# Turning part of the attention weights by VectorE squares and DMA instead of TensorE transposes

**Trace summary.** The page is one execution under the profiler, slowest core; times in us unless marked ns, Lnnn a source line. Parts: engine busy times, 40 slices in busy tenths (PEclk is TensorE's granted clock), DMA queues, the critical chain, the costliest instruction groups (busy, mean ns, idle before and its releaser), DMA issues.

```text
span 785.8 us, 12506 instructions
## 1 busy us (share of the span) xinstructions
PE 751.3 (96%) x4249; PEld 557.6 (71%) x4249; DVE 480.2 (61%) x1201; ACT 449.6 (57%) x1004; POOL 396.5 (50%) x336
## 2 busy tenths in 40 slices
PE   7869999999999999999999999999999999989696
PEld 3458686868777776868686878778686868675585
DVE  1556474757666565747475666656574757567765
ACT  2447566556566575655656665656565656554433
POOL 1244655646463636465564646363656546450361
PEclk9979999999999999999999999999999999999999
DMA  8323512020120203030201102020203010100002
GB/s 294 90 78 124 180 30 92 25 83 25 34 76 28 87 22 94 15 99 17 88 28 45 59 28 88 28 88 21 95 15 94 21 58 27 40 20 29 1 2 107
DMA packets 22592, 48.59 MB, mean 62 GB/s; under 512 B 4864, under 2 KB 5760, under 8 KB 22272
## 3 DMA queue, kind: packets, MB, share of 16 engines
q1 hardware_dynamic: 22528, 47.78, 19.4%
HBM read 35.83 MB, written 2.23 MB: 48 GB/s over the span
## 4 chain that ended last, share of the span: by engine, by line
PE 90%; DVE 5%; ACT 2%; DMA 1%; issue 1%; SPq 0%; POOL 0%; ACTq 0%; DVEq 0%
PE bank_ps L527 17%; PE bank_ps L518 16%; PE bank_ps L503 10%; PE bank_ps L507 9%; PE bank_ps L505 9%; PE bank_ps L550 4%; PE bank_ps L552 4%; PE bank_ps L551 4%; PE bank_ps L468 2%; PE bank_ps L536 2%; PE bank_ps L484 2%; PE bank_ps L486 2%; PE bank_ps L487 2%; PE bank_ps L485 2%; PE bank_ps L488 2%; PE bank_ps L641 1%
## 5 line engine op out<-in xcount | busy, mean ns | idle before, releaser
L1054 DVE CUSTOM_DVE_ANT_0 bank_ps<-bank_ps,maskrow 128x128 f32<-128x128 f32 (+7 forms) x256 | 195.8, 765 | 196.2 <-PE bank_ps L507 195.9
L805 ACT ACTIVATE probs_sb<-bank_ps,low_col 128x128 f32<-128x128 f32 (+7 forms) x256 | 190.0, 742 | 113.9 <-DVE low_col L1054 109.6
L794 ACT ACTIVATE turned<-bank_ps 128x512 f32<-128x512 f32 (+1 forms) x192 | 104.4, 544 | 147.1 <-PE bank_ps L518 145.0
L518 PE MATMUL bank_ps<-id,probs_sb 128*128 128x128 f32 x1152 | 169.2, 274 | 0.2 <-ACT probs_sb L805 0.2
L518 PEld LDWEIGHTS bank_ps<-id,probs_sb 128*128 128x128 f32 x1152 | 138.7, 141 | 14.2 <-ACT probs_sb L805 0.5
L527 PE MATMUL bank_ps<-turned,values 128*64 128x512 f32 (+3 forms) x768 | 141.1, 496 | 0.0
L954 POOL TENSOR_TENSOR q_lo<-raw,q_hi 128x512 fp32r<-128x512 f32 x62 | 79.8, 1287 | 116.1 <-ACT q_hi L768 113.9
L503 PE MATMUL bank_ps<-key_hi,q_hi 128*128 128x512 f32 (+5 forms) x384 | 118.5, 363 | 9.9 <-DMA key_lo<-key_lo 6.6
L503 PEld LDWEIGHTS bank_ps<-key_hi,q_hi 128*128 128x128 f32 x384 | 70.9, 190 | 61.0 <-ACT probs_sb L805 24.6
L507 PE MATMUL bank_ps<-key_hi,q_lo 128*128 128x512 f32 (+5 forms) x384 | 110.8, 343 | 0.0
L505 PE MATMUL bank_ps<-key_lo,q_hi 128*128 128x512 f32 (+5 forms) x384 | 110.7, 342 | 0.0
(11 more groups left out here) (153 smaller groups left out, 962.0 us busy)
## 6 DMA issues: line engine op xcount, KB each, us to landing
qw_sb<-in_qw SPq DMA_DIRECT2D x16, 576.0 KB, 5.5
ow_sb<-in_ow SPq DMA_DIRECT2D x16, 576.0 KB, 4.7
swp<-raw SPq DMA_DIRECT2D x128, 64.0 KB, 2.0
att<-inv_rows SPq DMA_DIRECT2D x64, 128.0 KB, 2.9
y<-in_x SPq DMA_DIRECT2D x1, 2048.0 KB, 9.2
out<-turned SPq DMA_DIRECT2D x8, 256.0 KB, 2.0
turned<-in_xT SPq DMA_DIRECT2D x4, 256.0 KB, 4.4
cos_sin<-in_tables SPq DMA_DIRECT2D x1, 1024.0 KB, 9.7
```

The lines of the kernel that those rows point to most:

```text
L518: mm = pe.transpose(o[:, (j - 4 * c) * P:(j - 4 * c + 1) * P], probs(unit)[:, j * P:(j + 1) * P], id32[:, :])
L794: act.activation(turned(unit, 0), o[:, 0:n * P].rearrange("p (j q) -> p j q", j=n), ACT.Copy).then_inc(act_freed, 1)
L805: act.activation(by_piece(probs(u), u), score_ps(u), ACT.Exp, scale=-1.0, bias=low_col[:, u:u + 1], accum_out=sum_col[:, u // 8, column(u) ...
L1054: dve.tensor_tensor_reduce(out=o, in0=o, in1=by_piece(maskrow[:, S - width(u):], u), scale=-SCALE, scalar=BIG, op0=ALU.add, op1=ALU.min, a ...
```

**Old kernel.**

| | before |
|---|---|
| median of 3 runs | 789.06 us (787.2 to 790.03) |
| the profiled execution's own time | 787.56 us |
| its span | 785.8 us |
| TensorE busy | 751.3 us (96%) |
| VectorE busy | 480.2 us (61%) |
| ScalarE busy | 449.6 us (57%) |
| GpSimd busy | 396.5 us (50%) |
| DMA queue 1, share of 16 engines | 19.4% (47.78 MB) |
| share of TensorE in the chain that ended last | 90% |
| of this, L518 (the transposes) | 16% |
| granted TensorE clock, mean of the span | 0.992 of full speed |

**Reference program.**

```python
q_lat = jnp.einsum('bhsd,hdr->bhsr', q_nope, wuk)
scores = jnp.einsum('bhsr,btr->bhst', q_lat, c_kv) + jnp.einsum('bhsd,btd->bhst', q_rope, k_rope[:, 0])
scores = scores / jnp.sqrt(jnp.float32(DN + DR))
scores = jnp.where(causal, scores, jnp.finfo(scores.dtype).min)
probs = jax.nn.softmax(scores, axis=-1)
out_lat = jnp.einsum('bhst,btr->bhsr', probs, c_kv)
out = jnp.einsum('bhsr,hdr->bhsd', out_lat, wuv)
...
return out @ w_out
```

**Modification.** The second half of a pair's slots runs its query blocks in the order 7, 6, 5, 4. Blocks 6 and 7 (4 of the 16 units of a pair, 30 of its 72 transposes) are no longer turned by TensorE. ScalarE writes their exponentials to `far_sb` with the 128 keys of a block split in four groups of 32; VectorE transposes them in place in squares of 32x32; then each of the 16 squares' groups (a, b) belongs on partitions 32 b: twelve DMAs for each query block move the groups with a != b, and four ScalarE copies move those with a = b. `turned1` has a new layout, and `attend`'s second half reads it in runs of 32 elements. `attend`, `output`, `query` and the steps that hang on them move to other slots. The last stage's weights are loaded in the last pair, to places that are then free.

```diff
 def block_of(u):
-    return u // 2
+    return u // 2 if u < T else UNITS - 5 - u // 2
+
+def far(u):
+    return block_of(u) >= 6
...
-        probs_sb = sb("probs_sb", [P, 4, S])
+        probs_sb = sb("probs_sb", [P, 4, 6 * P])
+        far_sb = sb("far_sb", [P, 4, 4, 8 * 32])
-        turned1 = sb("turned1", [P, 2, 8, BANK])
+        turned1 = sb("turned1", [P, 2, 4, 4, 8 * 32])
...
+        def far_probs(u):
+            return far_sb[:, u - T, :, 0:32 * (block_of(u) + 1)]
+
+        def far_group(batch, a, b):
+            return far_sb[32 * a:32 * a + 32, 2 * batch:2 * batch + 2, b, 0:32 * (8 - batch)]
+
+        def far_home(batch, a, b):
+            return turned1[32 * b:32 * b + 32, :, 3 - batch, a, 0:32 * (8 - batch)]
...
+            def move_far(n, batch):          # SyncE
+                sp.wait_ge(far_turned, 4 * n + 2 * batch + 2)
+                if n >= 1:
+                    sp.wait_ge(att_done, 2 * n)
+                for a in range(4):
+                    for b in range(4):
+                        if a != b:
+                            sp.dma_start(far_home(batch, a, b), far_group(batch, a, b)).then_inc(far_moved[batch], 16)
...
             for g in range(PAIRS):
                 turn_query(g, 1, 0)
                 turn_query(g, 1, 1)
...
                 if g >= 1:
+                    move_far(g - 1, 1)
                     write_inverse(g - 1, 1)
                     read_inverse(g - 1, 1)
...
                 write_inverse(g, 0)
                 read_inverse(g, 0)
+                move_far(g, 0)
...
             def turn(g, u):                  # TensorE
                 pair, unit = turned_in(g, u)
-                if pair < 0:
+                if pair < 0 or far(unit):
                     return
...
-                        src = turned1[:, h, j, s:] if c else turned0[:, h, j, s:]
+                        src = turned1[:, h, s // P:, :, 32 * j:32 * j + 32] if c else turned0[:, h, j, s:]
...
+                for batch in range(2):       # start_attend1
+                    pe.wait_ge(far_moved[batch], 12 * UNF * (n + 1))
+                pe.wait_ge(far_kept, 8 * (n + 1))
...
                 if u == 3 and old:           # fillers
+                    output(g - 1, 0, g)
+                if u == 4 and old:
+                    output(g - 1, 1, g)
+                if u == 5 and old:
                     start_attend1(g - 1, g)
                     attend(g - 1, 1, 0, 2)
-                if u == 4 and old:
+                if u == 6 and old:
                     attend(g - 1, 1, 2, 4)
-                if u == 5 and old:
+                if u == 7 and old:
                     attend(g - 1, 1, 4, 8)
-                if u == 6 and nxt:
+                if u == 8 and old:
+                    output(g - 1, 2, g)
+                if u == 9 and nxt:
                     query(g + 1, 0, 0, g)
-                if u == 7 and nxt:
+                if u == 10 and nxt:
                     query(g + 1, 0, 1, g)
...
-                if u == 12:
+                if u == 11:
                     start_attend0(g, g)
                     attend(g, 0, 0, 2)
-                if u == 13:
+                if u == 12:
                     attend(g, 0, 2, 4)
+                if u == 12 and old:
+                    output(g - 1, 3, g)
...
             def exponentials(g, u):          # ScalarE
+                if far(u):
+                    o = far_probs(u).rearrange("p b (j q) -> p j b q", q=32)
+                    scores = score_ps(u).rearrange("p (j b q) -> p j b q", b=4, q=32)
...
+            def keep_far(n, batch, groups):
+                act.wait_ge(far_turned, 4 * n + 2 * batch + 2)
+                if n >= 1:
+                    act.wait_ge(att_done, 2 * n)
+                for a in groups:
+                    act.activation(far_home(batch, a, a), far_group(batch, a, a), ACT.Copy).then_inc(far_kept, 1)
...
+                if u == 2 and old:           # ScalarE's extras
+                    keep_far(g - 1, 1, (0, 1))
+                if u == 3 and old:
+                    keep_far(g - 1, 1, (2, 3))
...
-                if u == 11 and nxt:
+                if u == 13 and nxt:
                     round_query(g + 1, 0, 0)
-                if u == 13 and nxt:
+                if u == 13:
+                    keep_far(g, 0, (0, 1))
+                if u == 14:
+                    keep_far(g, 0, (2, 3))
+                if u == 15 and nxt:
                     round_query(g + 1, 0, 1)
+                if u == 15:
+                    round_attended(g, 0)
...
+            def turn_far(n, u):              # VectorE
+                dve.wait_ge(exped, UNITS * n + u + 1)
+                dve.transpose(far_probs(u), far_probs(u)).then_inc(far_turned, 1)
...
+                if u in (0, 1) and old:      # VectorE's extras
+                    turn_far(g - 1, u + 10)
+                if u in (11, 12):
+                    turn_far(g, u - 3)
```

More of the change, by code:

```diff
@@ L74, in slot_jobs @@
     pair, unit = turned_in(g, u)
-    names = [f"t{unit}_{c}" for c in range(pieces(unit))] if pair >= 0 else []
+    names = [f"t{unit}_{c}" for c in range(pieces(unit))] if pair >= 0 and not far(unit) else []
     nxt, old = g + 1 < PAIRS, g >= 1
@@ L80, in slot_jobs @@
     names += ["n"] * (u == 2 and old) + ["m"] * (u == 2 and nxt)
-    names += ["a_0"] * (u == 6 and nxt) + ["b_0"] * (u == 7 and nxt)
+    names += ["a_0"] * (u == 9 and nxt) + ["b_0"] * (u == 10 and nxt)
     if old:
-        names += {8: ["o_0", "o_1"], 9: ["o_2"], 10: ["o_3"], 11: ["o_4"], 13: ["o_5"], 14: ["o_6"], 15: ["o_7"]}.get(u, [])
+        names += {3: ["o_0"], 4: ["o_1"], 8: ["o_2"], 12: ["o_3"], 13: ["o_4"], 14: ["o_5"], 15: ["o_6", "o_7"]}.get(u, [])
     return names
@@ L196, in build @@
         inv_dram = nc.dram_tensor("inv_rows", (2, 2, BANK), F32, kind="Internal").ap()
-        flat = turned1[:, :, :, :].rearrange("p a b n -> p (a b n)")
+        flat = turned1[:, :, :, :, :].rearrange("p h i a n -> p (h i a n)")
         at = [0]
@@ L225, in build @@
         key_swp = y[:, 2:4, :].rearrange("p i d -> p (i d)")
-        x1T = probs_sb
+        x1T = far_sb[:, :, :, :].rearrange("p k b n -> p k (b n)")
+        base_w = cos_sin[:, :, :].rearrange("p a s -> p (a s)").rearrange("p (k n) -> p k n", k=KD)
+        up_w = qw_sb[:, 0:D]
+        hr_w = qw_sb[:, D:D + KD * HW].rearrange("p (k n) -> p k n", k=KD)
         base_hi = [c1_hi[:, :].rearrange("p (k n) -> p k n", k=2), c1_lo[:, :].rearrange("p (k n) -> p k n", k=2)]
@@ L256, in half, with score_pieces @@
             return slice(c * BANK, (c + 1) * BANK)
+        def score_pieces(u):
+            bank, n, w = 2 * (u % 2), pieces(u), width(u)
+            cuts = [0, BANK, w] if far(u) else [c * w // n for c in range(n + 1)]
+            return [(bank_ps[:, bank + c, 0:hi - lo], slice(lo, hi)) for c, (lo, hi) in enumerate(zip(cuts, cuts[1:]))]
         def score_ps(u):
             bank, n, w = 2 * (u % 2), pieces(u), width(u)
+            if far(u):
+                return bank_ps[:, bank:bank + n, :].rearrange("p c w -> p (c w)")[:, 0:w]
             return bank_ps[:, bank:bank + n, 0:w // n]
         def by_piece(t, u):
-            return t.rearrange("p (c w) -> p c w", c=pieces(u))
+            return t if far(u) else t.rearrange("p (c w) -> p c w", c=pieces(u))
+        def far_probs(u):
[4 more added lines that the diff above has]
+            return turned1[32 * b:32 * b + 32, :, 3 - batch, a, 0:32 * (8 - batch)]
         def probs(u):
@@ L273, in turned, with laid @@
             lo, hi = (0, 4) if c == 0 else (4, i + 1)
-            return turned1[:, h, lo:hi, (i - 4) * P:(i - 3) * P]
+            return turned1[:, h, i - 4, :, :].rearrange("p a (j q) -> p j a q", q=32)[:, lo:hi, :, :]
+        def laid(o, unit, n):
+            if block_of(unit) < 4:
+                return o.rearrange("p (j q) -> p j q", j=n)
+            return o.rearrange("p (j a q) -> p j a q", j=n, q=32)
         def blocks(unit, c):
@@ L312, in build @@
         exped = sem("exped")
+        far_turned = sem("far_turned")
+        far_moved = [sem("far_moved0"), sem("far_moved1")]
+        far_kept = sem("far_kept")
         inverted = sem("inverted")
@@ L421, in _ @@
                     place_keys(1)
+                if g == PAIRS - 1:
+                    n = KD * D
+                    sp.wait_ge(st_rot_lo, 2 * PAIRS)
+                    sp.wait_ge(job_done, done_at(g - 1, "m"))
+                    sp.dma_start(up_w, ffn_w[:, n + KD * HW:]).then_inc(ld_ffn, 16)
+                    sp.dma_start(hr_w, ffn_w[:, n:n + KD * HW].rearrange("p (k n) -> p k n", k=KD)).then_inc(ld_ffn, 16)
                 if g >= 1:
+                    move_far(g - 1, 1)
                     write_inverse(g - 1, 1)
@@ L431, in _ @@
                 if g == 1:
[L432 to L436, removed]
                     sp.dma_start(bias_sb[:, :], bias.partition_broadcast(P).rearrange("p a s -> p (a s)")).then_inc(ld_ffn, 16)
@@ L441, in _ @@
```

(135 more changed lines are left out.)

3 lines of the change are left out of this document (removed).

**Estimate beforehand.** The prediction took TensorE to bound the kernel, busy 45.89 us of a 46 us window. From 789 us it took 48 us for transposes and added 16 us for bunched work: 757 us, range 739 to 781 us.

**After the run.** Change in run time: +14.3%.

The changed kernel took 900.33 us (median of 4 runs, 898.29 to 906.98) where the kernel before took 789.21 us beside it (787.2 to 790.03): a ratio of 1.143, 95% interval 1.136 to 1.149. It is slower by 111 us.

The account below looks back on a forecast made before the run.

Parts of the forecast that it names:

- bunched work on ScalarE and VectorE: From slot 11 to slot 3 of the next pair: TensorE stands about 1 us per pair, 16 us given back.
- The step that failed: Moves of the turned squares: their DMAs have several slots to land in and should end no wait; no time added.
- The strongest way to the other side: Second half's product: moved squares and ScalarE copies come late, TensorE stands 4 us per pair, about 805 us; slower, chance 0.11.
- TensorE's saving: Per pair of heads 30 transposes leave TensorE: 3.0 us, 48 us over 16 pairs, 741 us by this alone.
- ScalarE's part: Per pair ScalarE loses four copies of 0.6 us and gets eight of about 0.6 us: +2.4 us.
- 1.23 us estimated: VectorE's four transposes per pair, up to 1024 elements: 1.23 us each, about 4.8 us, +2.3 us after evictions saved.

**Why the prediction was wrong.**

The forecast was 757 us, faster; measured were 900.33 us against 789.21 us. Its sum was the time before, less the transposes that TensorE loses, plus a wait for bunched work on ScalarE and VectorE. The DMAs that move the turned squares stood in it with nothing, and that step failed.

**The step that failed: "the DMAs have several slots to land in and should not be what ends a wait".** They are what ends TensorE's longest wait in 15 of the 16 pairs. It gave them several slots to land in and put no price on the queue that issues them. An issue takes 0.60 us of SyncE's queue and the next follows after 0.64 us, so twelve take 7.7 to 8.9 us. The second twelve of a pair also start late: VectorE turned their block only in the first two slots of the next pair, up to 483.49 us in the pair shown, and SyncE had to issue the exchange of the queries first. They were issued from 485.31 us, and the last landed at 495.24 us, while TensorE was ready for the product of turned weights and values at 489.92 us. TensorE waited 5.15 us in a mean pair. After the wait shown the granted clock was 0.50: eight matmuls took 3.68 us and not 1.94 us, and the next scores about 0.4 us longer; in the mean of the pairs this cost 2.1 us. Together that is 7.3 us for a pair, and a pair with the moves takes 49.9 us and one without them 42.6 us, 7.3 us less. This is the main cause of the outcome: with the DMAs left out the kernel took 792.06 us, 108 us less.

**Count and place, not bytes.** With a quarter of the bytes in the same 24 DMAs of a pair the kernel took 922.03 us; with the same bytes in 12 DMAs it took 824.71 us; with all 24, but the second block turned earlier and its twelve issued right behind the first twelve, ahead of the queries' exchange, it took 807.38 us, and no wait of TensorE for the squares was left. The queue of issues has room for 24 in a pair (15.5 to 16.8 us of 43), but not for twelve between slot 1 of the next pair, where the changed kernel has their block ready, and slot 5, where TensorE needs it.

The number could be read before the change. The timeline of SyncE in the trace of the kernel before has the same kind of issue, 64 KB from SBUF to SBUF, and what it takes:

```profile
435.71 0.54 SPq L363 DMA_DIRECT2D swp<-raw  x1
436.30 0.59 SPq L364 DMA_DIRECT2D swp<-raw  x1
437.35 0.51 SPq L363 DMA_DIRECT2D swp<-raw  x1
437.90 0.59 SPq L364 DMA_DIRECT2D swp<-raw  x1
```

An issue of 0.59 us and a gap of 0.05 us make a new one every 0.64 us. From the end of ScalarE's second copy of the queries, behind which their exchange is issued, that makes 1.2 us for the exchange, 7.0 us to the start of the twelfth move, and 2.0 us from there to its landing, 10.2 us. TensorE's work up to the product is read from the same trace: slot 2 takes 2.5 us, the scores and transposes of slots 3, 4 and 5 take 0.6, 0.9 and 0.9 us, two outputs 1.5 us, together 6.4 us, of which the copy itself takes the first 0.6 us. A wait of about 10.2 - 5.8 = 4.4 us could be summed ahead of any run, for every pair; 5.15 us came.

The Trainium skill, page "Perfetto Trace Analysis", section "What 'DMA-bound' means", names the issuing engine's sequencer as a limit of its own beside the DMA engines, to be seen as a solid row of DMA slices. The trace agrees: twelve issues in a row over 8.56 us, at a DMA share of 0.32 in the window of the wait. The page "DMA: Bandwidth & Descriptors", section "Issuing engines are not separate DMA queues", says that the time to initiate a DMA "is usually small relative to the DMA itself". For a single one the issue took 0.60 us here, of the 2.0 us from its start to the landing. For twelve in a row it does not hold: the last issue began 8.0 us after the first, and its DMA landed 2.0 us later, so by the measurement the issues are the larger part.

**The strongest way to the other side was named, and sized too small.** It said that moved squares and ScalarE's copies come late, TensorE stands for 4 us in a pair, 805 us. The mechanism was right for the moved squares. The 4 us were not worked out from SyncE's rows, and the clock behind the wait was left out: the moves cost 7.3 us in a pair. The copies cost another 2.4 us, but not by coming late themselves, as is told below. The slower outcome had a chance of 0.11; a sum from SyncE's rows would have made it the forecast.

**TensorE's saving had the right cause and was forecast too large.** 3.0 us for a pair, 48 us in all, were forecast from the starts of the rows. With the moves and ScalarE's copies of squares left out a pair went from 42.8 to 40.24 us, 2.56 us, and the kernel from 788.6 to 753.56 us, 35 us. Of the 13 us that are missing, 0.44 us in each of 14 steady pairs are 6 us; of 6 us in the first and the last pair only 1.9 us came, in the last; and the time before the first steady pair and behind the last pair grew by 2.9 us. Why a steady pair gave 2.56 us and not 3.0 us, no run shows.

**ScalarE's part was seen and mis-sized.** The bunched work was to cost 1 us in a pair, 16 us in all. ScalarE's eight copies of squares cost 42.6 - 40.24 = 2.4 us in a pair: with the moves alone left out the kernel took 792.06 us, with these copies left out too 753.56 us, 38.5 us less. The copies of 32 partitions took 0.60 us each, as forecast, but they stand ahead of copies out of PSUM that free the ring of three banks, and TensorE waits 0.81 and 1.20 us in a pair for those, 31.5 us in the whole run. By itself this eats up the saving: 35 us saved, 38.5 us lost, and the kernel without the moves is 0.6% slower than the one before.

**VectorE** turned a 128x1024 unit in 1.24 us, against 1.23 us estimated, and the trace puts no wait of TensorE in a steady pair of the changed kernel down to it.

**What to carry to other kernels.**

When a change splits a transfer, price it first by the count of issues and not by the bytes: take the duration of one issue from the issuing engine's timeline, multiply, add it behind whatever that queue waits for, and set the end against the slot of the consumer. A queue that has room for all its issues in a pair can be the bottleneck between one event and the next: making the second block ready earlier and issuing the same 24 DMAs in one row gave back 93 of the 108 us. TensorE's waits of 3.6 to 6.3 us here cost more than themselves, as the matmuls behind them ran at about half the clock; and copies added to the engine that frees PSUM banks are to be counted against those banks, not against the engine's average load.

**What the hardware showed beyond the expected.**

- An issue from SBUF to SBUF took 0.597 us (median of 384, of 64 and 56 KB) for 32 partitions, 0.637 us (median of 192) for 32 to 96 partitions (56 to 192 KB), and 0.686 us (median of 384) for 8 partitions (16 and 14 KB). Fewer bytes did not make it shorter. What makes it longer for 8 partitions stays open.
- A ScalarE copy of 32 partitions by 512 elements took 0.624 us, and one of 128 partitions by 512 elements out of SBUF 0.619 us: a quarter of the data for the same time.
- VectorE's transposes in squares of 32x32 took 1.241 us for 128x1024 (128 squares) and 0.20 us for a single square.
- After the wait of 5.67 us the granted clock was 0.50 for the next 3.7 us. With six DMAs for a block the waits were shorter: behind 12 waits of 1.5 to 1.7 us the product took 1.94 us eleven times, which is the full clock's time, and 3.51 us once; behind waits of 2.25, 2.46 and 3.04 us it took 2.53, 1.94 and 2.46 us.
